# Expert rows gathered by a slot table built from one-hot products, with layer 1's results added to the output by index

**Profiler page.** One profiled execution on the slowest core, in us unless ns is written; L12 is line 12 of the kernel. 1 busy time (PEld: TensorE's weight loads), 2 busy tenths in 40 slices (PEclk: granted clock), 3 DMA queues, 4 the chain that ended last, 5 costly groups with the idle time before them and its releaser, 6 DMA issues. The chain is left out here.

```text
span 2603.4 us, 41458 instructions
## 1 busy us (share of the span) xinstructions
PE 1889.2 (73%) x9976; PEld 1473.6 (57%) x9976; DVE 1532.2 (59%) x3628; ACT 1039.9 (40%) x2274; POOL 1547.6 (59%) x1234
## 2 busy tenths in 40 slices
PE   1788877877777896499458867666666508999980
PEld 0556643434434686499447744444444508999980
DVE  8888855555555323266566566666666505666653
ACT  4676610000000133365433355555555305565650
POOL 0445447777777300778611277777776077778766
PEclk9999988687777796699779988988888558999995
DMA  8000033333333300566300033333335046666654
GB/s 343 1 1 1 1 121 105 105 105 105 105 105 105 49 0 22 204 243 229 127 19 21 31 108 108 108 108 108 108 108 98 0 149 221 241 235 233 252 182 148
DMA packets 114677, 303.57 MB, mean 117 GB/s; under 512 B 25364, under 2 KB 64408, under 8 KB 101464
## 3 DMA queue, kind: packets, MB, share of 16 engines
q0 software_dynamic: 50816, 130.72, 18.1%
q1 hardware_dynamic: 44096, 152.25, 16.0%
q10 hardware_dynamic: 19736, 20.29, 2.2%
HBM read 256.59 MB, written 46.57 MB: 116 GB/s over the span
## 5 line engine op out<-in xcount | busy, mean ns | idle before, releaser
L893 PE MATMUL p_part<-edge_rows,one_hot 128*128 128x256 f32 x1664 | 617.6, 488 | 296.0 <-DVE one_hot L743 131.4
L893 PEld LDWEIGHTS p_part<-edge_rows,one_hot 128*128 128x128 f32 x1664 | 324.9, 227 | 551.3 <-DVE one_hot L743 220.8
L664 POOL DMA_INDIRECT edge_rows<-xn_d,gather_idx x416 | 393.9, 947 | 152.4 <-issue 123.1
L664 POOL DMA_INDIRECT edge_rows<-xj_d,gather_idx x416 | 393.9, 947 | 134.0 <-issue 115.7
L1318 POOL TENSOR_TENSOR w_lo_e<-w_raw_early,w_hi_e 128x2048 fp32r<-128x2048 f32 x72 | 332.5, 4635 | 68.8 <-ACT w_hi_e L1281 68.8
L792 DVE TENSOR_TENSOR node_sums<-node_sums,p_part 128x256 f32 x416 | 174.6, 420 | 201.6 <-PE p_part L893 199.0
L1301 ACT ACTIVATE p_H_e<-p_H_e,bias_e 128x256 f32<-128x256 f32 x384 | 155.9, 444 | 228.7 <-PE p_H_e L1375 228.7
L684 ACT ACTIVATE att<-a_rows,edge_rows 128x128 f32 x416 | 161.3, 399 | 211.0 <-DMA edge_rows<-xj_d,gather_idx 209.6
L672 ACT ACTIVATE gather_idx<-sorted_edges 128x4 int32 (+1 forms) x214 | 42.6, 201 | 505.7 <-PE p_part L893 480.9
L364 POOL DMA_INDIRECT edges_d<-scatter_rec,scatter_idx x115 | 129.4, 1125 | 191.9 <-ACT scatter_rec L409 161.8
L743 DVE SCALAR_TENSOR_TENSOR one_hot<-iota_row,sorted_edges,att 128x128 f32<-128x128 f32 x416 | 144.4, 347 | 147.7 <-ACT att L684 137.7
(11 more groups left out here) (335 smaller groups left out, 3974.9 us busy)
## 6 DMA issues: line engine op xcount, KB each, us to landing
w_raw_early<-in_f_w SPq DMA_DIRECT2D x78, 1024.0 KB, 5.3
w_raw_e<-in_f_w SPq DMA_DIRECT2D x24, 1024.0 KB, 5.2
rows_e<-rows_d SPq DMA_DIRECT2D x50, 256.0 KB, 2.8
rows_d<-zero_rows SPq DMA_DIRECT2D x24, 512.0 KB, 18.2
y_d<-out_rows_e ACTq DMA_DIRECT2D x48, 256.0 KB, 3.1
edge_rows<-xn_d,gather_idx POOLq DMA_INDIRECT x416, 2.7
edge_rows<-xj_d,gather_idx POOLq DMA_INDIRECT x416, 2.8
bias_e<-in_f_b SPq DMA_DIRECT2D x50, 132.0 KB, 2.2
```

Of the source, the lines that this page charges most:

```text
L664: g.indirect_dma_start(out=rows[:, s, :], out_offset=None, in_=table, in_offset=bass.IndirectOffsetOnAxis(ap=idx[:, s // QT, s % QT:s % QT ...
L893: nc.tensor.matmul(part[s % 4][0:P, 0:D], hot[:, s, :], rows[:, s, 0:D], start=True, stop=True).then_inc(summed, 1)
```

**Old kernel.**

| What | Value |
|---|---|
| Time, median of 3 runs | 2605.22 us (2603.17 to 2605.72) |
| The profiled execution's own time, and its span | 2605.17 us, 2603.4 us |
| Busy: TensorE, VectorE, ScalarE, GpSimd | 73%, 59%, 40%, 59% of the span |
| TensorE busy, slices 32 to 39 of 40 (tenths) | 0 8 9 9 9 9 8 0 |
| TensorE's granted clock, the same slices (tenths) | 5 8 9 9 9 9 9 5 |
| GpSimd's residue of one odd chunk's second weights, to that of the next odd chunk (layer 1) | starts at 2354.78 and 2377.84 us |
| VectorE in an even chunk of layer 1: split of one pair of hidden tiles | 0.69 + 0.69 us |
| ScalarE: high part of one weight tile, 128x2048 | 1.91 us |

**Computes.**

```python
# layer 0: C = ceil(1.25 * 3125 / 8)
idx = argmax(probs); prb = probs[idx]; pos = place of the row in its expert; kept = pos < C
buf = zeros((E, C, D)).at[idx, pos].set(x, mode='drop')
ybuf = relu(buf @ w1 + b1) @ w2 + b2
x = x + nan_to_num(ybuf[idx, min(pos, C - 1)] * (prb * kept))
# layer 1
top_w, top_i = top_k(xf @ Wg + bg, 2); top_w = softmax(top_w)
for e in range(E):
    out += w_dense[:, e:e + 1] * (gelu(xf @ W1[e] + b1[e]) @ W2[e] + b2[e])
x = x + out
```

**Change tried.** The DRAM slot buffers, their zero fill, the scatters of `route` and `combine` of layer 1 go. In `route`, VectorE makes two one-hot tiles per pick from the slot number (its low 7 bits, 128 wide; its high bits, 32 wide in layer 0 and 64 in layer 1, times the node number, in layer 1 also times the gate), and TensorE sums their products over the 25 row tiles into a table: slot to node, and in layer 1 slot to gate. Empty slots point at spare zero rows. The normed rows go to DRAM in plain order. In `experts` GpSimd gathers each chunk's rows by the table with two indirect DMAs, two chunks ahead. The residue of the second weights moves from GpSimd to VectorE. In layer 1 the output tensor is first filled with the rows, ScalarE multiplies the results by the gates, and GpSimd adds them to the output with two accumulating indirect DMAs a chunk.

```diff
 build:       experts(nc, a, k, 1)
-        combine(nc, a, k, 1)
 prepare, SyncE:
-                for buf, rows in ((k.buf[0], X * ROW0 + CH), (k.buf[1], NCH * CH + CH)):
-                    for r in range(0, rows, ZR * 128):
-                        sp.dma_start(buf[r:r + m, :]..., zero[:, 0:m // 128 * D]).then_inc(zeroed, 16)
 route, SyncE:
+                for i in range(2):
+                    sp.dma_start(k.xn_d[NP + i * P:NP + (i + 1) * P, :], k.x_all[:, T, :])...
+                if layer:
+                    sp.dma_start(a["out"][0:NP + P, :].rearrange("(t p) c -> p t c", p=P), k.x_all[:, :, :])...
+                for r in range(GR):
+                    sp.wait_ge(kept_x, GT + (r + 1) * GT)
+                    sp.dma_start(k.xn_d[r * GT * P:(r + 1) * GT * P, :]..., k.xn[:, ts, :])...
+                sp.wait_ge(chunks_ready, 1)
 route, GpSimd:
-                for t in range(T):
-                    for i in range(picks):
-                        g.indirect_dma_start(out=k.buf[layer], out_offset=...(ap=k.slots[:, i, t:t + 1], axis=0),
-                                             in_=k.xn[:, t, :], in_offset=None).then_inc(scattered, 16)
-                g.wait_ge(scattered, 16 * T * picks)
 route, TensorE:
+                for i in range(picks):
+                    pe.wait_ge(what_ready, i + 1)
+                    for t in range(T):
+                        last = nc.tensor.matmul(pS[:, 0:VALUES * HT], slot_low[i][:, t, :], slot_what[i][:, t, :, :]...,
+                                                start=i == 0 and t == 0, stop=i == picks - 1 and t == T - 1)
 route, VectorE:
+                def place(i, slot):
+                    wide = [P, T, HT]
...
+                    ch.link(v.tensor_tensor(hot, k.iota[0:P, 0:HT]..., high_f[:, :]..., ALU.is_equal))
+                    ch.link(v.tensor_tensor(slot_what[i][:, :, 0, :], hot, node[:, :]..., ALU.mult))
+                    if layer:
+                        ch.mark(v.tensor_tensor(hot, hot, k.gate[:, i, :]..., ALU.mult))
+                    ch.mark(v.tensor_tensor(slot_low[i][:, :, :], k.iota[0:P, :]..., low_f[:, :]..., ALU.is_equal))
...
+                v.wait_ge(slot_mm, 1)
...
+                ch.link(v.scalar_tensor_tensor(k.slot_node[:, 0:HT], pS[:, 0:HT], -1.0, empty[:, :], ALU.add, ALU.add))
 experts, ScalarE, at the end of a chunk:
+                        if layer:
+                            for t in range(nt):
+                                s.wait_ge(biased, 1 + n * nt + t + 1)
+                                s.activation(y[h][:, t, :], y[h][:, t, :], ACT.Copy, scale=k.slot_gate[...]).then_inc(scaled, 1)
 experts, GpSimd:
-                        low(1, 1 - h, n + 2)
-                        low(0, h, n + 3)
+                def pick(n, h):
+                    g.tensor_copy(pick_idx[:, h, :], k.slot_node[:, bass.ds(n * nt, nt)]).then_inc(pick_staged, 1)
+                    for t in range(nt):
+                        g.indirect_dma_start(out=rows[h][:, t, :], out_offset=None, in_=k.xn_d,
+                            in_offset=...(ap=pick_idx[:, h, t:t + 1], axis=0)).then_inc(rows_in[h], 16)
+                def add(r, h, begin):
+                    n = r * 2 + h
+                    g.wait_ge(scaled, (n + 1) * nt)
...
+                        g.wait_ge(y_out[1 - h], (r + h) * 16 * nt)
+                        g.sem_inc(y_free[1 - h], 1)
...
+                    for t in range(nt):
+                        g.indirect_dma_start(out=out, out_offset=...(ap=add_idx[:, h, t:t + 1], axis=0),
+                            in_=y[h][:, t, :], in_offset=None, compute_op=ALU.add).then_inc(y_out[h], 16)
+                pick(0, 0); pick(1, 1); low(0, 1); low(1, 2)
+                # each chunk n:
+                        g.wait_ge(turned, 1 + n + 1)
+                        pick(n + 2, h)
+                        low(h, n + 3)
+                        if layer:
+                            add(r, h, begin)
 experts, VectorE, in a chunk behind split_x(n + 1):
+                        low_second(1 - h, n + 2)   # waits for w_hi[1], then lo = raw - hi of the second weights
```

More of the change, by code:

```diff
@@ L40 @@
 NCH = (2 * NP + X * (CH - 1)) // CH
+SLOT_TILES = (CHUNKS0 * CH // 128, NCH * CH // 128)
 PK = KD * FF
@@ L159, in __init__ @@
         self.lnt = sb("ln_tmp", [P, 4, T])
-        self.slots = sb("slots", [P, 2, T], I32)
-        self.back = sb("slots_back", [P, 2, T], I32)
+        self.back = sb("slots_back", [P, T], I32)
         self.gate = sb("gates", [P, 2, T])
+        self.slot_node = sb("slot_node", [128, SLOT_TILES[1] + CH // 128], I32)
+        self.slot_gate = sb("slot_gate", [128, SLOT_TILES[1]])
         self.valid = sb("row_valid", [P, T])
@@ L618, in aggregate @@
     width = (D, XJW)[layer]
-    table = (k.xn_d, k.xj_d)[layer]
+    table = (k.xn_d[0:NP, :], k.xj_d)[layer]
     sums = k.x_all if layer else k.acc
@@ L1031, in route @@
         e2, inv, pos, keep, node = sb("e2", [P, T]), sb("inv", [P, T]), sb("pos", [P, T]), sb("keep", [P, T]), sb("node", [P, T])
+        HT, VALUES = SLOT_TILES[layer], layer + 1
+        slot_i, low_i, low_f, high_f = sb("slot_i", [P, T], I32), sb("low_i", [P, T], I32), sb("low_f", [P, T]), sb("high_f", [P, T])
+        slot_low = [sb(f"slot_low{i}", [P, T, 128]) for i in range(picks)]
+        if layer:
+            free = k.xnT[:, :, :].rearrange("p i n -> p (i n)")
+            slot_what = [free[:, i * T * VALUES * HT:(i + 1) * T * VALUES * HT]
+                         .rearrange("p (t v h) -> p t v h", t=T, v=VALUES) for i in range(picks)]
+        else:
+            slot_what = [sb("slot_what", [P, T, VALUES, HT])]
+        empty, none_i, none = sb("slot_empty", [128, HT]), sb("none_i", [128, 2], I32), sb("none", [128, 2])
         ch_i, chn, cto = sb("chunks_i", [P, X], I32), sb("chunks", [P, X]), sb("chunks_to", [P, X])
@@ L1051, in _ @@
                                  .rearrange("e p c -> p (e c)")).then_inc(k.w_in[p][n], 16)
+                sp.wait_ge(rows_out, 16 * (GR + 2))
+                if layer:
+                    sp.wait_ge(begun_out, 32)
             @block.gpsimd
@@ L1113, in _ @@
                 nc.tensor.matmul(pN[0:P, 0:T * X], k.ones[0:P, 0:P], hot, start=True, stop=True).then_inc(cum_ready, 1)
+                for i in range(picks):
+                    pe.wait_ge(what_ready, i + 1)
+                    for t in range(T):
+                        last = nc.tensor.matmul(pS[:, 0:VALUES * HT], slot_low[i][:, t, :],
+                                                slot_what[i][:, t, :, :].rearrange("p v h -> p (v h)"),
+                                                start=i == 0 and t == 0, stop=i == picks - 1 and t == T - 1)
+                last.then_inc(slot_mm, 1)
             @block.vector
@@ L1153, in _ @@
                     ch.mark(v.tensor_tensor(k.gate[:, 1, :], k.gate[:, 0, :], e2[:, :], ALU.mult))
+                def place(i, slot):
+                    wide = [P, T, HT]
+                    ch.link(v.tensor_copy(slot_i[:, :], slot))
+                    ch.mark(v.tensor_scalar(low_i[:, :], slot_i[:, :], 127, None, ALU.bitwise_and))
+                    ch.link(v.tensor_scalar(slot_i[:, :], slot_i[:, :], 7, None, ALU.logical_shift_right))
+                    ch.mark(v.tensor_copy(low_f[:, :], low_i[:, :]))
+                    ch.link(v.tensor_copy(high_f[:, :], slot_i[:, :]))
+                    hot = slot_what[i][:, :, VALUES - 1, :]
+                    ch.link(v.tensor_tensor(hot, k.iota[0:P, 0:HT].unsqueeze(1).broadcast_to(wide),
+                                            high_f[:, :].unsqueeze(2).broadcast_to(wide), ALU.is_equal))
+                    ch.link(v.tensor_tensor(slot_what[i][:, :, 0, :], hot, node[:, :].unsqueeze(2).broadcast_to(wide), ALU.mult))
+                    if layer:
+                        ch.mark(v.tensor_tensor(hot, hot, k.gate[:, i, :].unsqueeze(2).broadcast_to(wide), ALU.mult))
+                    ch.mark(v.tensor_tensor(slot_low[i][:, :, :], k.iota[0:P, :].unsqueeze(1).broadcast_to([P, T, 128]),
+                                            low_f[:, :].unsqueeze(2).broadcast_to([P, T, 128]), ALU.is_equal))
+                    ch.join()
+                    v.sem_inc(what_ready, 1)
+                if layer == 0:
+                    ch.link(v.tensor_scalar(cx[:, :], cix[:, :], float(CH) / ROW0, 0.25 * CH / ROW0 - 0.5, ALU.mult, ALU.add))
+                    ch.link(v.tensor_scalar(cx[:, :], cx[:, :], ROUND, ROUND, ALU.add, ALU.subtract))
+                    v.tensor_scalar(k.chunk_x[:, :], cx[:, :], float(X - 1), None, ALU.min).then_inc(chunks_ready, 1)
                 v.wait_ge(cum_ready, 1)
@@ L1170, in _ @@
                     ch.link(v.scalar_tensor_tensor(mx[1][:, :], pos[:, :], float(CAP0 - 1), at[1][:, :], ALU.min, ALU.add))
[L1171 to L1180, removed]
+                    ch.mark(v.tensor_copy(k.back[:, :], mx[1][:, :]))
```

(116 more changed lines are left out.)

61 lines of the change are left out of this document (29 added, 32 removed).

**Predicted.** The prediction took the chunk loop to stay bound by TensorE at 11.5 us a chunk. Savings of 18 + 33 + 63 less 7 us for tight engines gave 107 us, so 2498 us, range 2474 to 2540.

**After the run.** The edit cost 1.0% of the run time.

The changed kernel takes 2632.48 us (median of 5 runs, 2620.97 to 2641.98) against 2605.25 us: a ratio of 1.0101 with a 95% interval of 1.0071 to 1.0132. It is slower by 1%, where 4% faster was forecast.

The account below looks back on a forecast made before the run.

Parts of the forecast that it names:

- The savings outside the loops: Layer 0's scatters, layer 1's scatters and the final gathers: replacing or removing these was to save 18, 33 and 63 us.
- The chunk loop stays bound by TensorE: Chunk loops of both layers: TensorE busy 9 tenths at 11.5 us a chunk, 7 us allowed over all chunks.
- VectorE's term: Chunk loop: VectorE gains a residue of 2048 x 1.17 ns = 2.4 us a chunk, on about 7.7.
- GpSimd's term: Chunk loop: 4.6 us of residue plus two gathers and, in layer 1, two adds, about 10 us a chunk.
- VectorE's residue should come first in a chunk: Chunk loop: order expected of VectorE's residue, given as the reason for only 6% on its waiting out GpSimd's 4.6 us.
- The way to slower: Chunk loop: VectorE's residue waits out GpSimd's 4.6 us, 14.7 against 11.5; 48 chunks lose 150 us, about 2645; chance 6%.

**Why the prediction was wrong.**

The main cause: VectorE's new residue and GpSimd's residue, both subtractions with two inputs in SBUF, do not run at the same time. In 36 of 50 cases VectorE's took 5.9 to 7.4 us instead of 2.28, and each of the 36 ends 2.14 to 2.16 us behind the end of a GpSimd residue of 4.6 us: it waited that out. GpSimd's adds of a chunk in turn wait for results that VectorE makes behind its residue, so the two engines' chains came to stand in series, 16.2 us a chunk in layer 1 against TensorE's 11.5, and the loops of the profiled execution grew by 149 us. With GpSimd's residue left out the loops were within 5 us of before, and the kernel took 2497.3 us.

- **The savings outside the loops** were forecast as 18, 33 and 63 us, 114 together. They came out as 13.6, 38.2 and 60.9, 112.7 together. Layer 0 gained less mostly because its 25 products, 50 matmul instructions in the trace at a granted clock of 0.50, took 10.9 us, not 7.
- **"The chunk loop stays bound by TensorE", with 7 us allowed** is the step that failed: 149.4 us in the profiled execution. VectorE's term was right, its residue takes 2.28 us alone (forecast 2.4). What was wrong above all was to count the engines as if they were independent. GpSimd's term was too small as well: its chain of layer 1 is about 13 us (forecast 10), more than TensorE's 11.5, so the loop would have left TensorE's bound even without the collision.
- **"VectorE's residue should come first in a chunk"** was the reason for giving the collision 6%. In 10 of the 36 long cases it did not: GpSimd's residue was already running, as at 1077.79 against 1078.49 us. In the other 26 it did by the recorded starts, as at 2349.01 against 2349.64 us, and still ended 2.16 us behind GpSimd's end at 2354.25; a gather of GpSimd was running at that moment, with the residue right behind it. Where VectorE's started with neither a gather nor a residue of GpSimd running, it took 2.28 us, and GpSimd's residue, if it started inside it, took 5.7 to 6.6 us instead of 4.6.
- **The way to slower** that the prediction named, VectorE waiting out 4.6 us in each chunk, was priced at 150 us and 2645. It is what happened: 149.4 us, 2632.5 us by the median. The mechanism was seen; its chance was wrong by far. That the price fits so well is luck: it was 3.2 us in each of 48 chunks, where the trace has 4.7 us in most of layer 1's (VectorE also waits 1.5 us a chunk for ScalarE), about 2.6 in eight of layer 0's, and 0 to 1.7 where the collision had ended.
- **GpSimd's chain** was the second thing missed, hidden behind the first. Making GpSimd's residue wait for VectorE's of the same chunk, with all work kept, gave 2553.5 us, 1.9% faster than before, and layer 1 then ran at GpSimd's 13.5 us. The 56 us from there to the 2497.3 without GpSimd's residue lie in layer 1: from VectorE's first residue there to its last it is 432.5 against 374.8 us, in layer 0 188.3 in both.

That each explanation by amount of work falls is shown by two runs: VectorE doing both residues took 2566.0 us, less than with one, and with GpSimd doing a 3.5 us memset in place of its residue it took 2495.0 us (one run). Putting the second residue back on GpSimd took 2658.6 us (one run): with two gathers and two adds a chunk it has no room.

The Trainium skill ("SBUF — State Buffer", who interferes with whom) states that a VectorE instruction with two SBUF inputs contends with a GpSimd instruction that reads SBUF and not with one that only writes it. Both halves agree with the runs: 7.34 us beside the subtraction, 2.28 to 2.36 beside the memset. The same page of the Trainium skill ("SBUF — State Buffer", two separate sides) says that whichever starts first keeps the port for the whole instruction. The trace agrees in 17 cases: the 10 where GpSimd's residue was running first, and 7 where VectorE's was and GpSimd's ended 4.5 us behind it. In the 26 others the recorded starts of the two residues say the opposite. Why VectorE loses from ahead there stays open. A gather of GpSimd was still running when it started (2348.64 to 2349.63 us in the chunk above), but a gather alone costs VectorE nothing: with GpSimd's residue left out, VectorE's took 2.28 us in 17 chunks of layer 1 with a gather running at its start.

The single runs lie further apart than before, 2621 to 2642 us against 2603 to 2606. In the one trace the collision ends in each layer after a chain of chunks, and the rest run at 11.5 to 13.2 us. In layer 1 it ends where a gather of GpSimd was issued 0.5 us later than in the chunks before: VectorE's residue started 0.08 us ahead of that gather (2576.06 against 2576.14 us) and took 2.28 us. That the chunk where it ends differs from run to run would explain the spread; it was not shown.

**What to carry to other kernels.**

Before work is moved between VectorE and GpSimd, list for both which instructions read two operands from SBUF or read it at all, and price the moved one as if it also waited out the other engine's longest reader. If the sum exceeds the loop's pitch, fix the order by a semaphore: GpSimd's residue waiting for VectorE's of the same chunk gave 2553.5 us here, waiting for that of the next chunk 2839.1. Or keep all such work on one engine (2566.0 us). An order that merely comes about is no protection: here it went against VectorE for 28 chunks of layer 1 in a row, and turned when one gather came 0.5 us late. Look also at what waits behind the moved work on the other engine, for a collision can put both chains in series.

**What the runs showed of the hardware that was not expected.**

- The wait goes both ways. Seven of GpSimd's residues that started inside VectorE's took 5.7 to 6.6 us instead of 4.6 and ended 4.5 us behind it. GpSimd's copy of two indices takes 0.18 us alone and 2.26 us behind VectorE's residue, and one gather, started 0.08 us behind VectorE's residue, took 3.06 instead of 0.98 (at 2576.14 us). The copy, in the timeline of the changed kernel:

```profile
1069.73 2.26 POOL L1367 COPY pick_idx_e<-slot_node 128x2 int32<-128x2 int32 x1
```

- An accumulating indirect DMA keeps GpSimd for 1.6 us where a gather of as many rows takes 1.0, and lands later. DMA issues of the changed kernel, with the median us to landing at the end:

```profile
rows_e<-xn_d,pick_idx_e POOLq DMA_INDIRECT x100, 4.7
out<-out_rows_e,add_idx_e POOLq DMA_INDIRECT x64, 7.6
```

- An indirect DMA that waits for the copy of its own indices on GpSimd starts 0.8 us behind that copy. The small things together made GpSimd's chain of layer 1 about 13 us and not 10.
